# A graph network on one core: edges counted in lists of 128 slots for four destinations, instead of 512 slots for twenty

**Profiler page.** The page is one execution under the profiler, slowest core; times in us unless marked ns, Lnnn a source line. Parts: engine busy times, 40 slices in busy tenths (PEclk is TensorE's granted clock), DMA queues, the critical chain, the costliest instruction groups (busy, mean ns, idle before and its releaser), DMA issues.

```text
span 2585.9 us, 44683 instructions
## 1 busy us (share of the span) xinstructions
PE 2143.8 (83%) x16033; PEld 1889.5 (73%) x16033; DVE 2078.1 (80%) x3287; ACT 2000.1 (77%) x2794; POOL 339.0 (13%) x703
## 2 busy tenths in 40 slices
PE   0677774888989889898988989889889988988997
PEld 0444443778878788887877888788878878878885
DVE  1799997998788779978887888788789879968642
ACT  0599983778878778887887788788778878877984
POOL 0100000111112011111211111121112121111100
PEclk9999996989999999999999999999999999999997
DMA  4000000000000000000000000000000000000000
GB/s 139 9 0 0 0 1 1 1 1 1 2 1 1 1 2 1 1 1 2 1 1 2 1 1 1 2 1 1 2 1 1 1 2 1 1 1 9 11 21 16
DMA packets 19300, 15.94 MB, mean 6 GB/s; under 512 B 3763, under 2 KB 18712, under 8 KB 19032
## 3 DMA queue, kind: packets, MB, share of 16 engines
q1 hardware_dynamic: 13354, 11.21, 1.5%
q10 hardware_dynamic: 5662, 1.87, 0.3%
q0 software_dynamic: 96, 0.32, 0.0%
HBM read 11.56 MB, written 6.00 MB: 7 GB/s over the span
## 4 chain that ended last, share of the span: by engine, by line
PE 35%; issue 20%; DVE 16%; ACT 7%; POOL 6%; DVEq 0%; POOLq 0%; ACTq 0%
PE psum L1984 23%; DVE ring L1830 8%; DVE largest L1806 6%; PE psum L1965 6%; ACT psum L2148 3%; PE psum L1898 2%; ACT ring L2155 2%; PE psum L1883 1%; PE psum L1935 1%; DVE peak L1814 1%; POOL node_major L1715 1%; PE psum L1944 1%; POOL dst_cols L1752 1%; POOL dst_cols L1742 1%; ACT drop_row L2127 1%
## 5 line engine op out<-in xcount | busy, mean ns | idle before, releaser
L1984 PE MATMUL psum<-hidden,ring 125*125 125x129 f32 x11250 | 1534.3, 284 | 33.0 <-ACT held_sums L2172 27.4
L1984 PEld LDWEIGHTS psum<-hidden,ring 125*125 125x125 f32 x11250 | 1379.3, 194 | 109.9 <-issue 45.5
L1830 DVE SCALAR_TENSOR_TENSOR ring<-psum,counts 125x625 f32<-125x625 f32 x1125 | 867.1, 804 | 386.6 <-PE psum L1965 382.8
L2148 ACT ACTIVATE psum<-drop_row,al_drop 125x625 f32<-125x625 f32 x1125 | 849.2, 784 | 369.5 <-DVE ring L1830 366.4
L1806 DVE SCALAR_TENSOR_TENSOR largest<-counts,al_tiny,largest 125x625 f32<-125x625 int8 (+1 forms) x752 | 870.8, 1159 | 8.6
L2155 ACT ACTIVATE ring<-ring 125x1250 f32<-125x1250 f32 x563 | 694.7, 1234 | 0.9 <-DVE ring L1830 0.8
L1965 PE MATMUL psum<-dst_rows,src_rows 125*125 125x512 bf16 x2250 | 497.6, 303 | 50.8 <-ACT psum L2148 49.2
L1965 PEld LDWEIGHTS psum<-dst_rows,src_rows 125*125 125x125 bf16 x2250 | 273.3, 138 | 72.7 <-ACT psum L2148 60.1
L424 PE MATMUL psum<-code_hot,lane_hot 128*125 128x500 bf16 x628 | 198.6, 440 | 67.7 <-DVE code_hot L368 67.7
L424 PEld LDWEIGHTS psum<-code_hot,lane_hot 128*125 128x125 bf16 x628 | 120.5, 192 | 145.5 <-DVE code_hot L368 112.9
L461 ACT ACTIVATE counts<-sums 125x500 int16 (+2 forms) x157 | 169.7, 1081 | 17.6
(11 more groups left out here) (161 smaller groups left out, 1091.9 us busy)
## 6 DMA issues: line engine op xcount, KB each, us to landing
windows_d<-packed_d SPq DMA_DIRECT2D x1, 4084.0 KB
hidden<-in_x ACTq DMA_DIRECT2D x5, 312.5 KB
hidden<-in_x SPq DMA_DIRECT2D x5, 312.5 KB
out<-hidden SPq DMA_DIRECT2D x5, 312.5 KB
all_firsts<-firsts_d SPq DMA_DIRECT2D x1, 664.1 KB
weights<-in_L_gnn_conv_W SPq DMA_DIRECT2D x1, 576.0 KB, 7.9
att<-in_L_gnn_conv_att_src SPq DMA_DIRECT2D x1, 576.0 KB, 9.5
att<-in_L_gnn_conv_att_dst SPq DMA_DIRECT2D x1, 576.0 KB, 11.5
```

The source lines that it names most:

```text
L1830: nc.vector.scalar_tensor_tensor(out=ring[0:LANES, n % RING, :], in0=bent(n), scalar=0.0, in1=counts[:, t, chunk_columns(c)], op0=ALU.min, ...
L1984: last = nc.tensor.matmul(sums(i), ring[0:LANES, n % RING, LANES * i:LANES * (i + 1)], hidden[0:LANES, l % 2, t, :], start=first and i % 3 ...
L2148: nc.scalar.activation(bent(n), drop_row[:, G % ROWS_KEPT, :], ACT.Relu, bias=al_drop[:, l % 2, t, 0:1]).then_inc(bent_ready, 1)
```

**Timings so far.**

| | us |
|---|---|
| median of 3 runs | 2586.43 (2583.18 to 2589.31) |
| the profiled execution, its own time | 2587.72 |
| its span in the trace | 2585.9 |
| VectorE busy, whole span | 2078.1 (80%) |
| ScalarE busy, whole span | 2000.1 (77%) |
| TensorE busy, whole span | 2143.8 (83%) |
| from the start to the first one-hot of the counting | 115.7 |
| counting, 157 blocks | 266.9 |
| the network, to the end | 2203.3 |

**Task.**

```python
def _gat_conv(x, src, dst, W, a_src, a_dst, b, n):
    h = x @ W
    al_s = h @ a_src
    al_d = h @ a_dst
    e = jax.nn.leaky_relu(al_s[src] + al_d[dst], NEG_SLOPE)
    m = jax.ops.segment_max(e, dst, num_segments=n)
    ex = jnp.exp(e - m[dst])
    denom = jax.ops.segment_sum(ex, dst, num_segments=n)
    alpha = ex / (denom[dst] + EPS)
    out = jax.ops.segment_sum(alpha[:, None] * h[src], dst, num_segments=n)
    return out + b
...
src = jnp.concatenate([edge_index[0], loop])
dst = jnp.concatenate([edge_index[1], loop])
h = jax.nn.relu(x @ enc_W[0] + enc_b[0])
...
for i in range(9):
    h = jax.nn.relu(_gat_conv(h, src, dst, conv_W[i], conv_att_src[i], conv_att_dst[i], conv_b[i], n))
...
return jax.nn.sigmoid(h)
```

**Change tried.** A list now holds 128 slots for four destinations (124 fetched edges and four self loops), so 784 lists instead of 157 blocks, and one matmul of 100 columns counts a list. One instruction writes the one-hots of 16 lists, and one copy and one store handle 16 lists (1,600 columns), in 49 steps that are unrolled instead of looped. Lanes and tiles are split before the lists are written, on the packed edges (125 lanes x 536), and the lists (3,125 rows of 512 B, 1.6 MB) are stored straight from SBUF, with no packed copy in DRAM. The search for rows compares 784 bases with one row's first destination at a time (25 comparisons), sums them on TensorE and turns the result; seven indirect gathers follow. `counts` is padded from 3125 to 3136 destinations. Transfers over 125 lanes (`x`, the edges, the lists, the result) are split into one of 112 lanes and one of 13, and the edge loads wait for a memset of the tail.

```diff
+CODES = BLOCK * TILES
+SPAN = 4
+SLOTS_OF_WINDOW = 128
+FETCHED = SLOTS_OF_WINDOW - SPAN
+AT_ONCE = 16
+GROUPS_OF_WINDOWS = -(-NODES // (SPAN * AT_ONCE))
+WINDOWS = GROUPS_OF_WINDOWS * AT_ONCE
+PADDED = SPAN * WINDOWS
+FOLDS = 7
+FOLD = WINDOWS // FOLDS
+LINES = 4
+CELLS = SPAN * TILES
+GRAIN = 17
+ROWS_PER_LANE = EDGES_PER_LANE // GRAIN
+ROWS = LANES * ROWS_PER_LANE
+REACH = EDGES_PER_LANE - GRAIN + SLOTS_OF_WINDOW
+LANE_BITS, TILE_BITS, SPAN_BITS = 7, 5, 2
+NODE_SHIFT = LANE_BITS + TILE_BITS
+NOWHERE = (1 << 12) - 1
 MANTISSA, BIAS_OF_BF16 = 7, 127
-LAST_BASE = NODES - BLOCK
-LAST_NEW = NODES - BLOCK * (BLOCKS - 1)
...
+        def half(g):
+            return 4 - 4 * (g % 2)
+        def cells(g, w):
+            at = 512 * half(g) + SLOTS_OF_WINDOW * w
+            return flat[0:LANES, at:at + CELLS]
+        def group_cells(g):
+            at = 512 * half(g)
+            return flat[0:LANES, at:at + SLOTS_OF_WINDOW * AT_ONCE].rearrange("p (w s) -> p w s", s=SLOTS_OF_WINDOW)[:, :, 0:CELLS].rearrange(
+                "p w (t i) -> p t w i", i=SPAN)
+        def turned_fold(n, k):
+            at = 512 * (2 * n + k // 4) + FOLD * (k % 4)
+            return flat[:, at:at + FOLD]
         @block.sync
...
         @block.sync
         def _(sp):
-            sp.dma_start(edges[:, 1, :], dst.rearrange("(p j) -> p j", p=LANES)).then_inc(edges_in, 16)
-            sp.dma_start(edges[:, 0, :], src.rearrange("(p j) -> p j", p=LANES)).then_inc(edges_in, 16)
+            sp.wait_ge(tail_set, 2)
+            for k, ends in ((1, dst), (0, src)):
+                sp.dma_start(edges[0:WHOLE_SIXTEENTHS, k, :],
+                             bass.AP(tensor=ends.tensor, offset=0, ap=[[EDGES_PER_LANE, WHOLE_SIXTEENTHS], [1, REACH]])).then_inc(edges_in, 16)
+                sp.dma_start(edges[WHOLE_SIXTEENTHS:LANES - 1, k, :],
+                             bass.AP(tensor=ends.tensor, offset=EDGES_PER_LANE * WHOLE_SIXTEENTHS,
+                                     ap=[[EDGES_PER_LANE, LANES - 1 - WHOLE_SIXTEENTHS], [1, REACH]])).then_inc(edges_in, 16)
+                sp.dma_start(edges[LANES - 1:LANES, k, 0:EDGES_PER_LANE],
+                             ends[EDGES - EDGES_PER_LANE:EDGES].rearrange("(a j) -> a j", a=1)).then_inc(edges_in, 16)
+            sp.wait_ge(packed_ready, 1)
+            for lanes in LANE_PARTS:
+                own = packed[lanes, :]
+                sp.dma_start(windows_d.rearrange("(p r) e -> p r e", r=ROWS_PER_LANE)[lanes, :, :],
+                             bass.AP(tensor=own.tensor, offset=own.offset,
+                                     ap=[own.ap[0], [GRAIN, ROWS_PER_LANE], [1, SLOTS_OF_WINDOW]])).then_inc(windows_out, 16)
             sp.dma_start(weights[:, :, :], conv_W.rearrange("l k n -> k l n")).then_inc(weights_in, 16)
             for k, a in enumerate((att_src, att_dst)):
                 sp.dma_start(att[:, k, :, :].rearrange("p l n -> p (l n)"),
                              a.rearrange("(o l) n -> o (l n)", o=1).broadcast_to([128, LAYERS * FEAT])).then_inc(weights_in, 16)
-            sp.wait_ge(firsts_ready, 1)
-            sp.dma_start(firsts_d.rearrange("(p j) -> p j", p=LANES), firsts[:, :]).then_inc(firsts_in, 16)
-            sp.wait_ge(packed_ready, 1)
-            sp.wait_ge(pool_setup, 2)
-            sp.dma_start(packed_d[0:EDGES].rearrange("(p j) -> p j", p=LANES), packed[:, :]).then_inc(packed_out, 16)
-            sp.dma_start(packed_d[EDGES:EDGES + FETCHED].rearrange("(a j) -> a j", a=1), beyond).then_inc(packed_out, 16)
...
-            for k in range(2):
+            pool.wait_ge(windows_out, 32)
+            for k in range(FOLDS):
                 nc.gpsimd.indirect_dma_start(
-                    out=window[:, k, 0:FETCHED], out_offset=None, in_=windows_d[:, :],
-                    in_offset=bass.IndirectOffsetOnAxis(ap=first_row[:, k:k + 1], axis=0)).then_inc(window_in[k], 16)
-            for k in range(2):
-                pool.wait_ge(window_in[k], 16)
+                    out=window[:, k, :], out_offset=None, in_=windows_d[:, :],
+                    in_offset=bass.IndirectOffsetOnAxis(ap=first_row[:, k:k + 1], axis=0)).then_inc(window_in, 16)
+            pool.wait_ge(window_in, 16 * FOLDS)
...
+            def pack(source, target, tile, a, b, out):
+                link(nc.vector.tensor_scalar(tile, source, 0.5, 1.0 / LANES, ALU.add, ALU.mult))
+                link(nc.vector.scalar_tensor_tensor(out=a, in0=tile, scalar=-float(LANES), in1=source, op0=ALU.mult, op1=ALU.add))
+                link(nc.vector.tensor_scalar(b, a, 0.0, float(LANES - (1 << LANE_BITS)), ALU.is_lt, ALU.mult))
+                link(nc.vector.scalar_tensor_tensor(out=a, in0=tile, scalar=float((1 << LANE_BITS) - LANES), in1=source, op0=ALU.mult, op1=ALU.add))
+                link(nc.vector.tensor_tensor(a, a, b, ALU.add))
+                return nc.vector.scalar_tensor_tensor(out=out, in0=target, scalar=float(1 << NODE_SHIFT), in1=a, op0=ALU.mult, op1=ALU.add)
+            dve.wait_ge(edges_in, 96)
+            link(nc.vector.tensor_copy(firsts[:, :], edges[:, 1, 0:EDGES_PER_LANE].rearrange("p (r g) -> p r g", g=GRAIN)[:, :, 0]))
+            pack(edges[:, 0, :], edges[:, 1, :], tile_i[:, :], part_a[:, :], part_b[:, :], packed[:, :]).then_inc(packed_ready, 1)
+            dve.wait_ge(pool_setup, 3)
+            for j in range(ROWS_PER_LANE):
+                if j >= LINES:
+                    dve.wait_ge(below_used, j - LINES + 1)
+                nc.vector.tensor_scalar(below[:, j % LINES, :], bases[:, :], firsts[:, j:j + 1], None, ALU.is_gt).then_inc(below_ready, 1)
+            link(pack(loop_i[:, :], loop_i[:, :], loop_tile[:, :], loop_a[:, :], loop_b[:, :], loops[:, :, :].rearrange("p k i -> p (k i)")))
+            dve.wait_ge(below_used, ROWS_PER_LANE)
+            nc.vector.tensor_copy(rows_below[:, :].rearrange("p (h w) -> p h w", h=2), psum[0:1, 0:2, 0:WINDOWS // 2]).then_inc(rows_ready, 1)
             normalise = encode.on_vector(dve)
+            dve.wait_ge(rows_turned, 1)
+            nc.vector.tensor_scalar(first_row[:, :], psum[0:FOLD, 2, 0:FOLDS], -1.0, 0.0, ALU.add, ALU.max).then_inc(first_row_ready, 1)
             next(normalise)
-            dve.wait_ge(firsts_in, 32)
...
+            dve.wait_ge(window_in, 16 * FOLDS)
+            link(nc.vector.tensor_copy(window[:, :, FETCHED:SLOTS_OF_WINDOW], loops[:, :, :]))
+            nc.vector.tensor_scalar(lane_i[:, :, :], window[:, :, :], (1 << LANE_BITS) - 1, None, ALU.bitwise_and).then_inc(lane_ready, 1)
+            link(nc.vector.tensor_scalar(part_i[:, :, :], window[:, :, :], NODE_SHIFT + SPAN_BITS, None, ALU.logical_shift_right))
+            dve.wait_ge(pool_setup, 8)
+            link(nc.vector.tensor_tensor(inside[:, :, :], part_i[:, :, :], number[:, :, :].broadcast_to([FOLD, FOLDS, SLOTS_OF_WINDOW]), ALU.is_equal))
+            link(nc.vector.tensor_scalar(part_i[:, :, :], window[:, :, :], LANE_BITS, (1 << (TILE_BITS + SPAN_BITS)) - 1,
+                                         ALU.logical_shift_right, ALU.bitwise_and))
+            nc.vector.scalar_tensor_tensor(out=code_b[:, :, :], in0=part_i[:, :, :], scalar=1.0, in1=inside[:, :, :],
+                                           op0=ALU.add, op1=ALU.mult).then_inc(code_ready, 1)
             run(normalise)
...
-            def one_hots(b, odd):
-                if not isinstance(b, int) or b > 1:
-                    dve.wait_ge(hot_used, PASSES * b - PASSES)
-                at = slice(b, b + 1) if isinstance(b, int) else bass.ds(b, 1)
-                nc.vector.tensor_tensor(lane_hot[:, odd, :, :], lane_numbers[:, :, :], lane_t[:, at, :].broadcast_to([128, LANES, PASSES]),
-                                        ALU.is_equal).then_inc(hot_ready, 1)
-                for j in range(PASSES):
-                    nc.vector.tensor_scalar(code_hot[:, odd, j, :], iota_i[:, :], code_t[:, j, at], None, ALU.is_equal).then_inc(hot_ready, 1)
...
+            def one_hots(g):
+                if g > 1:
+                    dve.wait_ge(hot_used, g - 1)
+                own = slice(AT_ONCE // LINES * g, AT_ONCE // LINES * (g + 1))
+                for numbers, wanted, hot, n in ((lane_numbers, lane_t, lane_hot, LANES), (code_numbers, code_t, code_hot, CELLS)):
+                    shape = [128, AT_ONCE // LINES, n, LINES]
+                    nc.vector.tensor_tensor(hot[:, g % 2, :, :, :], numbers[:, :, :, :].broadcast_to(shape), wanted[:, own, :, :].broadcast_to(shape),
+                                            ALU.is_equal).then_inc(hot_ready, 1)
+            def gather_bits(g):
+                dve.wait_ge(group_copied, g + 1)
+                if g:
+                    dve.wait_ge(bits_step, g)
+                group_bits = sums[:, g % 2, :, :].rearrange("p t d -> p (t d)").bitcast(I32)
+                nc.vector.tensor_tensor(bits[:, :], bits[:, :] if g else group_bits, group_bits, ALU.bitwise_or).then_inc(bits_step, 1)
+            for g in range(GROUPS_OF_WINDOWS):
```

(124 more changed lines are left out.)

268 lines of the change are left out of this document (82 added, 186 removed).

**Forecast.** The prediction took VectorE to bound the counting, with ScalarE close behind, and the loads of x to limit the part ahead. Savings of about 115, 22 and 3 us gave 2586 - 140 = 2446 us; predicted 2448, range 2415 to 2520.

**Effect.** The kernel now needs 6.2% less time.

The kernel after takes 2425.09 us (median of 4 runs, 2423.36 to 2427.61) against 2586.05 us of the kernel before: a ratio of 0.9378, 95% interval 0.9362 to 0.9394, so 161 us less. The prediction was 2448 us with a range of 2415 to 2520.

A forecast was written before the change was run, and what follows sets the result against it.

The forecast's parts named there:

- 267 to 150 us: Counting: 266.9 us before, forecast 150 us in all after, from a VectorE-set step; about 115 us saved.
- VectorE sets the new step: Counting: VectorE was expected to set each step's time, with ScalarE just under it.
- 2.9 to 3.1 us a step: Counting: estimated VectorE time for a step's one-hots and its OR of 800 words.
- 0.75 ns an element: Counting, ScalarE: price expected for copy and in-a-row store, about 1.4 us each for 1,600 columns.
- 1.75 ns an element: Counting, ScalarE: price of the old store reading every 25th value, from 1085 ns for 500 and 427 for 125.
- The rival that made the kernel slower: Counting: both ScalarE passes pay the strided price, 6.0 us a step, 296 us, total 2616 us; slower: chance 0.04.
- The milder rival: Counting: one ScalarE pass pays the strided price, or TensorE's weights cost 0.2 us a matmul; about 2500 us, no chance given.
- 1.5 us a step: Counting, TensorE: 16 short matmuls at 92 ns each take 1.5 us a step.
- The part ahead of the counting: The 115.7 us before counting starts: about 22 us saved, despite 25 added comparisons and seven gathers.
- 112 lanes instead of 125 and 1.6 MB should bring it to about 45 us: Ahead of the counting: encoder's first matmul, after the loads of x, moves from 67.8 to about 45 us.
- shrink a little: Ahead of the counting: the 48 us of encoder, turning and slot checks get slightly shorter.
- The last store of the result: End of the kernel: the result's last store may save 3 us.

**Why the prediction held, and where its terms missed.**

The sum was 140 us and 161 were measured; the direction was right and one term was half the size of what came.

The main cause of the 161 us is the counting: it fell from 268.1 to 151.2 us, because both engines that set it got about half as dear per destination at once, VectorE from 85 to 46 ns and ScalarE from 83 to 46. The prediction read 267 to 150 us from the busy times, and that term hit. What stands behind it was shown by undoing parts. With the store reading every 25th value again it took 3.08 instead of 1.54 us, and the kernel 2503 us: 74 us of the gain hang on the order in which the sums lie. With four lists a step instead of 16, the kernel took 2466 us: 40 us are saved fixed costs of instructions. ScalarE handles 25 columns for a destination before and after, so these two are all that could make it cheaper, and 74 + 40 is close to the 117 us that came, as ScalarE worked without a gap in both runs. VectorE had to fall with it: its one-hot elements per destination went from 125 to 56. That part was not run by itself; since ScalarE stood at 83 ns a destination before, when VectorE stood at 85, either engine made cheaper alone could have brought at most 2 ns a destination, 6 us.

That VectorE sets the new step, with ScalarE just under it, was wrong, though it cost the sum nothing: with VectorE's OR cut from 800 to 64 words, its idle time rose to 0.72 us in each step and the kernel took 2425.7 us as before. ScalarE sets the step, and VectorE is under it by about 0.04 us (an estimate from the overlaps in the trace), so that the forecast from VectorE hit is in part luck. Its 2.9 to 3.1 us a step name no price for the OR. The three instructions took 1195, 987 and 993 ns, 3.18 us in all, and fit into 2.96 us only since each begins 0.04 to 0.08 us before the one ahead ends.

ScalarE was mis-sized by its price for an element: the copy was put at 0.75 ns an element and took 1.49 us where about 1.4 was forecast, the store took 1.54 where 1.4 was. From 400 to 1,600 elements the store goes from 537 to 1537 ns and the copy from 486 to 1486, so 0.833 ns an element and 0.15 to 0.2 us of start, and it is the element that the forecast had too cheap. The Trainium skill, page "ScalarE: Activation LUTs", section "What ACT_TABLE_LOAD costs", states 186 ns + 0.833 ns an element for such an instruction. An estimate by it is 1519 ns for 1,600 elements, and this trace agrees within 2.2%.

The read price was named in the prediction, 1.75 ns an element for a strided store, and the run that put the stride back gave 3.08 us for 1,600 elements, where 3.0 follows from it. The Trainium skill, page "SBUF — State Buffer", section "Door 1: The DMA port swizzle", says that each access which goes to a new line of 16 bytes pays a penalty; values 50 bytes apart agree with it by this run. The rival that made the kernel slower assumed that price for both passes; its read of PSUM in runs of four costs nothing (1486 ns, 1494 in a row). Its 6.0 us for 49 steps are also 294 us and not 296, so 2613 us and not 2616. The milder rival, one pass at that price, was put at about 2500 us, and with the store put back the kernel took 2503.

TensorE was put at 1.5 us a step and took 2.1. Its clock stood at 0.50 during the counting, while the 92 ns a matmul behind the forecast came from a stretch at 1.00. What the clock costs shows in the kernel before with x split: the same five bf16 matmuls of 125 columns took 0.77 us at a clock of 0.50 and 0.45 us at 1.00. TensorE is idle for 0.87 us of each step, so this cost nothing.

The part ahead of the counting was mis-sized most: 22 us were forecast, 41.6 came. The step that failed is "112 lanes instead of 125 and 1.6 MB should bring it to about 45 us": the encoder's first matmul came at 35.6 us, and from there to the first one-hot 38.5 us passed instead of 47.9, where the prediction had them "shrink a little". The prediction took x as the limit; there were two limits in a row. And the two causes that it named for an earlier x do not add up: the split of x alone was enough, and so was the rest of the change without it. In the kernel before, with only x split into 112 and 13 lanes, the first matmul came at 28.6 us, but the time fell by only 15 us, as TensorE then waited 21.9 us for 1 KB that sat behind the lists. In the kernel after, with x alone put back to one transfer of 125 lanes, it came at 37.2 us, and the time did not change. In the kernel before, with the lists' rows split into 2112 and 13 besides x, bytes and source unchanged, the kernel took 2552.8 us, 37 less than before, and the counting began 35 us earlier. So 35 of the 41.6 us are to be had from the row counts of transfers, without the smaller lists and without their store from SBUF. The rest, 6 us, was not isolated. In the trace of before, VectorE checks the slots from 109.2 to 115.6 us, while the last turned slots are ready at 111.3; after, the first one-hot follows the last turned slots at once, which makes 4 us likely from there.

Why row counts matter is seen in the DMA share, the last number but one of a stretch, here of the kernel before:

```profile
30.00:43.00 13.00, 0.00 (x0) 0.00 (x0) 1.07 (x5) 0.00 (x0) 0.00 (x0) 1.00 0.33 122
```

With transfers of 125 lanes and of 2125 rows under way together it stood at 0.33, 5 of 16 engines, at 122 GB/s. With x split and the 2125 rows alone under way it was 0.33 and 0.34, so x had added no engine to theirs. With both split, the share reached 1.04 and the rate 271 GB/s. The Trainium skill, page "DMA: Bandwidth & Descriptors", section "Why a DMA increments its semaphore by 16 and not by 1", states the rule for transfers issued by ScalarE and SyncE as these are: the largest number up to 16 that divides the slowest dimension of both sides is the number of engines used, and the lowest-numbered ones are taken. By it both 125 and 2125 give 5, and the same five; the trace agrees with the 5, and which engines they are no row here shows. But the width of x alone explains nothing in the kernel after: put back to 125 lanes there, it took 2427.5 us, no difference, since the search for rows lasts until 27 us and x is in by then. A slow transfer costs time only where something waits for it.

The last store of the result was put at 3 us; from its issue to the end there are 10.0 us now and 11.4 before, so 1.4. The network got shorter by a further 1.8 us of 2202, for which no run was made.

**What to carry to other kernels.**

Where one engine is full and a second nearly so, price both per unit of result before and after: a change that halves one alone is worth only the distance to the other. Give a transfer a slowest dimension that is a multiple of 16, with the rest as a small second transfer, and look at the DMA share: here a long stretch at a steady 0.33 was 5 of 16 engines, and removing what waits for it first may only uncover the next wait behind the same transfer. When ScalarE must reorder values in one of two passes, compare what each costs: here a float32 read of PSUM in runs of four cost nothing (1486 ns, 1494 in a row), and a 2-byte read of SBUF of every 25th value doubled the pass (3076 ns, 1537 in a row).

**What the hardware showed unexpectedly.**

- TensorE's clock stood at 0.50 (1.2 of 2.4 GHz) through the whole new counting, with TensorE busy for 102.95 of 151.23 us. It was at 1.00 from 45 to 71 us, had fallen by 72 us after idle times of 1.8 and 1.7 us, and did not come back: TensorE worked from 76.2 to 80.3 us without a gap, and then stood idle for 0.2 us once and for about 0.87 us in each step. In the old counting it was also at 0.50 at first; TensorE worked from 116.4 to 122.1 us without a gap, and from 121 us to the end of the counting the clock was at 1.00, with 0.43 us idle in each block. 16 matmuls of 100 columns took 2.10 us, 131 ns each, and 25 of 125 columns at clock 1.00 took 92 ns each.
- A 1 KB transfer issued at 43.5 us behind 4.1 MB of lists landed after 18.8 us; the same transfer with nothing ahead of it landed in 1.7 us (kernel before, issued at 79.6 us).
- A GpSimd operation on 5 elements a lane took 1.17 us while VectorE worked on 1,024 elements a lane in float32 beside it, and the same operation 0.20 us once VectorE was idle (kernel before, at 84 and at 98 us). No run was made to isolate it.
